# The look-up's two comparison blocks interleaved element by element in their tile

### What is the reference?

```python
def _L0_gnn_ref(node_features, edge_index, edge_features, ...):
    h_src = node_features[src_idx]
    h_dst = node_features[dst_idx]
    msg_in = jnp.concatenate([h_dst, h_src, edge_features], axis=1)
    messages = jax.nn.relu(msg_in @ W_m1 + b_m1) @ W_m2 + b_m2
    aggregated = jax.ops.segment_sum(messages, dst_idx, num_segments=node_features.shape[0])
    upd_in = jnp.concatenate([node_features, aggregated], axis=1)
    updated = jax.nn.relu(upd_in @ W_u1 + b_u1) @ W_u2 + b_u2
    return _layer_norm(node_features + updated, gamma, beta)

def sage_conv(h, W_s, W_n, b):
    agg = jax.ops.segment_sum(h[src], dst, num_segments=N) * inv_deg
    return h @ W_s + agg @ W_n + b
```

### What was edited?

The tile keeps its size and its two buffers `b`. Within a buffer the 512 results for `a` = 0 and the 512 for `a` = 1 had each been contiguous; now they take turns, so each comparison writes every second bf16 element (a distance of four bytes), and each of the four matrix products of `look1` reads its 512 columns at the same distance. All instructions, their order and their waits stay.

```diff
         l_src = ring(part(3 * EC), 3)
-        l_step = part(2 * EC).bitcast(BF16).rearrange("p (b a n) -> p b a n", b=2, a=2)
+        l_step = part(2 * EC).bitcast(BF16).rearrange("p (b n a) -> p b a n", b=2, a=2)
```

### What does the profiler show before the change?

One profiled execution on the slowest core, in us unless ns is written; L12 is line 12 of the kernel. 1 busy time (PEld: TensorE's weight loads), 2 busy tenths in 40 slices (PEclk: granted clock), 3 DMA queues, 4 the chain that ended last, 5 costly groups with the idle time before them and its releaser, 6 DMA issues.

```text
span 1396.6 us, 27337 instructions
## 1 busy us (share of the span) xinstructions
PE 1295.8 (93%) x9228; PEld 1085.3 (78%) x9228; DVE 1080.3 (77%) x2107; ACT 891.3 (64%) x1815; POOL 978.2 (70%) x990
## 2 busy tenths in 40 slices
PE   0599999999999999789999999999999999999990
PEld 0477787777778777589898988888888888888870
DVE  2467777777777877577888777899999988888880
ACT  0356666666666666556665666777777777777760
POOL 4667777777777773466667771777777777777775
PEclk9899999999999999999999999999999999999995
DMA  6334445444443554277777785677777743333320
GB/s 112 80 70 113 108 96 116 113 109 109 115 108 89 121 122 85 66 196 189 191 182 196 180 208 131 156 182 168 181 185 169 171 118 93 96 98 98 99 84 33
DMA packets 298402, 179.36 MB, mean 128 GB/s; under 512 B 234088, under 2 KB 237514, under 8 KB 298212
## 3 DMA queue, kind: packets, MB, share of 16 engines
q1 hardware_dynamic: 265366, 144.78, 41.3%
q0 software_dynamic: 31360, 30.94, 10.7%
q10 hardware_dynamic: 1538, 1.90, 0.4%
HBM read 120.52 MB, written 60.01 MB: 129 GB/s over the span
## 4 chain that ended last, share of the span: by engine, by line
PE 90%; DVE 3%; DMA 2%; ACT 1%; issue 1%; POOL 1%; SPq 1%; ACTq 0%; DVEq 0%
PE psF L732 15%; PE psM L732 11%; PE psE L732 10%; PE psM L725 6%; PE psG L732 5%; PE psF L725 5%; PE psG L770 5%; PE psF L746 5%; PE psM L791 3%; PE psM L801 3%; PE psM L793 3%; PE psM L800 3%; PE psE L820 3%; PE psG L725 2%; PE psE L864 1%; PE psM L864 1%
## 5 line engine op out<-in xcount | busy, mean ns | idle before, releaser
L610 POOL DMA_INDIRECT er<-in_x,edges x376 | 376.2, 1001 | 136.0 <-issue 113.1
L610 POOL DMA_INDIRECT er<-x_rows,rows x196 | 185.2, 945 | 114.6 <-issue 53.0
L610 POOL DMA_INDIRECT er<-h_rows,rows x196 | 196.1, 1001 | 87.6 <-issue 59.4
L684 POOL DMA_INDIRECT out_rows<-held,edges x196 | 204.2, 1042 | 59.7 <-issue 59.7
L1420 DVE TENSOR_TENSOR_SCAN psM<-same,psM 64x512 f32<-64x512 f32 x98 | 125.2, 1278 | 11.5 <-DMA inv<-inv_line 4.8
L732 PE MATMUL psM<-bd_c,held 128*128 128x128 f32 x784 | 126.0, 277 | 0.5 <-DVE held L1374 0.5
L732 PE MATMUL psF<-bd_u,f_U 128*128 128x128 f32 x632 | 124.4, 279 | 0.8 <-ACT f_U L1010 0.8
L732 PE MATMUL psF<-bd_c,f_xT 128*128 128x128 f32 x632 | 124.2, 279 | 0.0
L1362 DVE TENSOR_REDUCE n_var<-held 128x8 f32<-128x512 f32 x98 | 66.8, 682 | 64.0 <-ACT held L1014 63.9
L732 PEld LDWEIGHTS psM<-bd_c,held 128*128 128x128 f32 x784 | 108.1, 193 | 8.7 <-DVE held L1374 4.4
L1018 ACT ACTIVATE f_std<-f_var,eps_c 128x8 f32<-128x8 f32 x196 | 58.0, 296 | 77.6 <-DVE f_var L1362 77.3
(11 more groups left out here) (228 smaller groups left out, 3580.7 us busy)
## 6 DMA issues: line engine op xcount, KB each, us to landing
xd<-in_x SPq DMA_DIRECT2D x98, 256.0 KB, 3.9
out_rows<-g_out SPq DMA_DIRECT2D x98, 256.0 KB, 2.0
held<-src_line SPq DMA_DIRECT2D x49, 256.0 KB, 4.1
x_rows<-held SPq DMA_DIRECT2D x98, 128.0 KB
same<-same_line SPq DMA_DIRECT2D x98, 128.0 KB
inv<-inv_line SPq DMA_DIRECT2D x98, 128.0 KB
h_rows<-late SPq DMA_DIRECT2D x98, 128.0 KB
same<-same_line SPq DMA_DIRECT2D x49, 130.0 KB
```

The source lines that it names most:

```text
L610: pool.indirect_dma_start(into, None, table, bass.IndirectOffsetOnAxis(index, 0)).then_inc(s, 16)
L684: pool.indirect_dma_start(out, bass.IndirectOffsetOnAxis(edges[:, SIDX, t:t + 1], 0), held[:, t * H:(t + 1) * H], None, bounds_check=bound ...
```

### How long did it take before?

| what | us | share of the span |
|---|---|---|
| profiled execution, its own time | 1399.07 | |
| span of the profiled execution | 1396.6 | |
| TensorE (PE) busy | 1295.8 | 93% |
| TensorE weight loads (PEld) busy | 1085.3 | 78% |
| VectorE (DVE) busy | 1080.3 | 77% |
| ScalarE (ACT) busy | 891.3 | 64% |
| GpSimd (POOL) busy | 978.2 | 70% |

### What was expected?

TensorE was taken to bound the first edge stage, the only one changed. 1397 us plus zero for TensorE's reads and 0 to 3 us at worst from VectorE's comparisons gave a forecast of 1397.4 us, range 1395 to 1403 us.

### Did it help?

New time over old: 1.0016, so close to no change.

The kernel after takes 1399.59 us (median of 19 runs, 1397.89 to 1401.02) against 1397.46 us before (19 runs on the same chips, 1395.15 to 1399.61). The ratio is 1.0016 with a 95% interval of 1.0009 to 1.0023: a small slowdown of about 2.1 us (1.3 to 3.2 us), real, but under 0.2%. The profiled execution of after has its own time of 1401.02 us and a span of 1398.6 us.

The account below looks back on a forecast made before the run.

Parts of the forecast that it names:

- the 0.2% that was held likeliest: Whole kernel: a time within 0.2% of before, given a chance of 0.71.
- One term of the sum: TensorE's four look-up products per chunk in the first edge stage: reading at four bytes runs at the same pace, zero cost.
- the bound in the first edge stage: First edge stage: TensorE busy 479.42 of 480 us at full clock; VectorE busy 366.58 us, 113 us to spare.
- lose 0.2 to 0.25 us each: VectorE's 98 comparisons, first edge stage: spread writes might cost 20 to 25 us, less than its 113 us idle.
- The 3 us of the sum: First edge stage: at worst, 0 to 3 us of VectorE's slower comparisons would reach TensorE.
- strongest rival: TensorE's 49 look-ups: four-byte fetches cost 0.86 us more each, 42 us, kernel 1439 us; slower by over 0.2%: chance 0.23.

### Why was the prediction right, and where a term was off?

The forecast was 1397.4 us, no change beyond 0.2%, in a range of 1395 to 1403 us; measured were 1399.59 us against 1397.46 us, ratio 1.0016 (1.0009 to 1.0023). The median lies in the range and within the 0.2% that was held likeliest, though the interval reaches just beyond it. Which engine bounds the stage, and that the other has room to spare, was foreseen rightly. One term of the sum was not.

The main cause of the measured 2.1 us: TensorE reads bf16 columns that stand four bytes apart about 4% slower than packed ones. Its 196 look-up products keep it busy for 52.29 us in place of 50.31 us, 10 ns each, and TensorE bounds that stage. With the spread reads alone, and the comparisons at their old length, it was 52.28 us and the stage 1.8 us longer; with the spread writes alone 50.30 us and the stage 0.1 us longer.

- The forecast took TensorE as the bound in the first edge stage, at the full clock, with VectorE idle for 113 of 480 us. Right: TensorE is busy for 478.93 of 480 us after the change too, at a granted clock of 1.00 (2.4 GHz), and 479.42 us before.
- It took TensorE's reading to run at the same pace at four bytes and put the term at zero. This step failed, by size: four products take 0.91 us in place of 0.86 us, some 2.0 us in all, which is about all of the result. No row of the kernel before had shown such a read.
- It let the comparisons lose 0.2 to 0.25 us each, 20 to 25 us of VectorE's time, of which TensorE would see 0 to 3 us. That VectorE's loss would be swallowed was right; its size was not. A comparison lasts 27 ns longer (506 in place of 479 ns), VectorE's busy time on all 98 grew by 1.0 us, and TensorE saw nothing of it: spread writes alone left the stage at 479.9 us against 479.8 us. The price had been taken from operations on two f32 tensors, as if packed bf16 results made the comparison fast; with packed f32 results it took 478 ns, so they did not. The 3 us of the sum were meant for this and covered the other term by luck.
- Its strongest rival was that TensorE fetches four bytes, two packed columns, at a time, so that four bytes of distance halve the pace and cost 42 us. Not at four bytes, where a product lost 10 ns and not 215. But the doubling exists, one step further: at eight bytes the four products took 1.79 us and the kernel 46 us more, at sixteen 3.58 us and 162 us more.

The Trainium skill ("SBUF — State Buffer", The DMA port swizzle) says that accesses run at full bandwidth as long as they hit a line of 16 bytes at least twice, and gives eight bf16 elements as the distance that costs nothing. At four bytes the traces nearly agree (0.91 us against 0.86 us). Beyond it they do not agree for TensorE's columns: at eight bytes, with two columns in each 16 bytes, the four products took 1.79 us, and at sixteen bytes, which are eight elements, 3.58 us. The measurement decides.

### What carries over to other kernels?

A layout that puts bf16 columns of a product's moving operand four bytes apart is nearly free (0.91 us for four products in place of 0.86 us here), so it may be used where it saves something elsewhere; at eight bytes the products take twice as long (1.79 us). Before a layout is changed, ask which of the tile's writers and readers bounds the stage: here both lost about 10 ns of busy time an instruction, and only the reader, TensorE, counted. When an engine is saturated its busy share can't show that it slowed down: compare instruction durations, its busy time on one tile, or the distance between the same two instructions in both traces. The busy time on the products came out as 50.31 and 50.30 us with packed reads and as 52.29 and 52.28 us with spread ones, each pair from two different kernels, while whole times of one kernel scattered by 3 us.

### What did the runs show of the hardware that was not expected?

- TensorE, bf16 columns of 512, four products: 0.86 us packed, 0.91 us at four bytes, 1.79 us at eight, 3.58 us at sixteen. The small loss at four bytes goes by the column (4.3 ns for 256 columns, 10 ns for 512).
- VectorE, a comparison of 512 f32 elements: 479 ns with packed bf16 results and 478 ns with packed f32 results, so twice the bytes cost nothing; 506 ns at four bytes, 792 ns at eight, 1556 ns at sixteen. Its busy time on the 98 of them was 41.91 us packed, then 42.87, 64.44 and 120.44 us. The knee is the same as for TensorE's reads; at eight and sixteen bytes the two were not measured apart.
- With columns sixteen bytes apart the granted clock of TensorE fell from 1.00 to 0.50 (2.4 to 1.2 GHz) at the end of 17 of the 49 look-ups, although TensorE was busy for 640.82 of the stage's 641.4 us. Its mean there was 0.95, and TensorE's other products took 27.7 us longer in all. In the kernels before and after, about as busy, the mean from 90 to 550 us was 1.00, and with columns eight bytes apart as well.
- A wait of 0.5 us for one gather near the end of the stage turned the chain of waits from 90% TensorE to 57% TensorE and 26% GpSimd: in a near tie the chain's shares say little.
